# The copy of the shared rotated keys behind the copy of the maxima, and their projection one step earlier

### Which function is being tuned?

```python
q = (x @ Wqa @ Wqb).reshape(b, n, h, 96)            # 4 batches, 512 tokens, 16 heads
q_nope, q_pe = q[..., :32], q[..., 32:]
ckv = x @ Wkva                                       # 128 compressed + 64 shared rotated
compressed_kv, k_pe = ckv[..., :128], ckv[..., 128:]
kv = (compressed_kv @ Wkvb).reshape(b, n, h, 64)
k_nope, v = kv[..., :32], kv[..., 32:]
k_pe = rope(broadcast(k_pe, h)); q_pe = rope(q_pe)   # the same k_pe for every head
scores = causal(concat(q_nope, q_pe) . concat(k_nope, k_pe)) / sqrt(96)
x = x + (softmax(scores) @ v) @ Wo
x = x + expert_by_token_id(layernorm(x))
x = x + top2_of_8_experts(layernorm(x))
```

### Which lines change?

The projection of the next batch's shared keys (kpe), its rotation on VectorE and the sum on GpSimd move from the third step of a batch to the end of its second. The copies of the rotated keys into KT wait, from the third group on, until the maxima of the group before have landed (s_nr counts 16 for each copy of maxima).

```diff
@@ class ProjectionOrder, step
-        if g == 2 and b + 1 < BATCH:
-            names.append(("kpe", b + 1))
...
         if g == 1 and b + 1 < BATCH:
-            names += [("qa", b + 1), ("ckv", b + 1)]
+            names += [("qa", b + 1), ("ckv", b + 1), ("kpe", b + 1)]
@@ sync
                 if k % NG < 2:
                     sp.wait_ge(s_kpe, k // NG + 1)
+                    if k >= 2:
+                        sp.wait_ge(s_nr, NEG_DONE * k)
                     first = (k % 2) * GROUP
                     sp.dma_start(KT[0:ROPE, first:first + GROUP, :],
                                  kps.unsqueeze(1).to_broadcast([ROPE, GROUP, SEQ])).then_inc(s_kp[k % 2], 16)
@@ gpsimd
-                if gi == 2 and b + 1 < BATCH:
+                if gi == 1 and b + 1 < BATCH:
                     kpe_sum(b + 1)
@@ vector
-                if gi == 2 and b + 1 < BATCH:
-                    rope_kpe(b + 1)
...
                 if gi == 0 and b + 1 < BATCH:
                     copy_odd("xT", b + 1, xT)
+                if gi == 1 and b + 1 < BATCH:
+                    rope_kpe(b + 1)
                 if gi == 1 and b > 0:
                     for t in range(TB):
                         ln2_stats(b - 1, t)
@@ tensor
-                if g == 2 and b + 1 < BATCH:
-                    kpe(b + 1)
                 values(n, 1)
...
                 if g == 1 and b + 1 < BATCH:
                     qa(b + 1)
                     ckv(b + 1)
+                    kpe(b + 1)
```

### What does the profiler show before the change?

How to read it: one execution, slowest core, us unless ns; L and a number is a source line. 1 busy time by engine, 2 the same in 40 slices (tenths; PEclk the granted TensorE clock), 3 DMA queues, 4 the chain that set the end, 5 groups by cost and what they waited for, 6 DMA issues and landing times. The chain is left out here.

```text
span 1102.2 us, 14495 instructions
## 1 busy us (share of the span) xinstructions
PE 961.8 (87%) x3938; PEld 515.1 (47%) x3939; DVE 476.7 (43%) x1250; ACT 314.2 (29%) x596; POOL 377.0 (34%) x353
## 2 busy tenths in 40 slices
PE   4798998899898998999279998399888999999993
PEld 2344454455445553454168887134333444444441
DVE  4556565766767664674722332463552000000000
ACT  1033232323333332333323332133111232332321
POOL 2543344455644363448400000430352223233231
PEclk9798999999999998999679999599998999999997
DMA  7732444334522254553023332352574454554542
GB/s 295 168 85 65 81 87 62 68 71 90 129 59 62 54 128 88 116 144 110 35 95 133 120 129 90 92 166 96 185 268 169 103 95 88 100 87 95 91 80 38
DMA packets 50813, 118.93 MB, mean 108 GB/s; under 512 B 6160, under 2 KB 6160, under 8 KB 48976
## 3 DMA queue, kind: packets, MB, share of 16 engines
q1 hardware_dynamic: 28336, 63.97, 24.8%
q0 software_dynamic: 11216, 29.76, 12.2%
q10 hardware_dynamic: 11216, 24.65, 6.1%
HBM read 47.18 MB, written 50.07 MB: 88 GB/s over the span
## 5 line engine op out<-in xcount | busy, mean ns | idle before, releaser
L784 PE MATMUL scoresT<-QT,KT 97*128 97x128 f32 (+3 forms) x512 | 170.5, 441 | 16.8 <-DMA QT<-negs 14.3
L603 ACT ACTIVATE PT<-scoresT 128x512 f32<-128x512 f32 (+1 forms) x176 | 98.1, 559 | 181.5 <-PE scoresT L786 171.4
L1198 PE MATMUL c_H<-w,c_xT 128*128 x312 | 143.6, 603 | 0.9 <-issue 0.2
L457 DVE CUSTOM_DVE_ANT_0 maxima<-maxima,masked 128x128 f32<-128x128 f32 (+3 forms) x256 | 121.4, 506 | 51.1 <-PE maxima L761 49.4
L1253 DVE TENSOR_TENSOR c_a<-c_H,c_sil 128x256 f32<-128x256 f32 x51 | 21.6, 424 | 224.4 <-ACT c_sil L1234 224.4
L784 PEld LDWEIGHTS scoresT<-QT,KT 97*128 97x128 f32 x512 | 86.2, 192 | 57.1 <-issue 30.4
L1198 PE MATMUL c_Y<-w,c_aT 128*128 (+1 forms) x204 | 96.2, 594 | 1.8 <-ACT c_aT L1240 0.9
L761 PE MATMUL maxima<-KT,QT 96*128 96x128 f32 (+3 forms) x256 | 90.2, 406 | 1.6 <-DVE negmax L457 1.3
L1198 PEld LDWEIGHTS c_H<-w,c_xT 128*128 128x128 f32 x312 | 56.1, 189 | 62.5 <-issue 61.5
L270 POOL TENSOR_TENSOR rot<-rot 128x512 f32<-128x512 f32 x16 | 20.3, 1270 | 167.6 <-DVE rot L438 167.6
L1624 POOL DMA_INDIRECT out<-c_y,tokens_cur x39 | 61.3, 1572 | 39.0 <-POOL tokens_cur L1620 32.6
(11 more groups left out here) (229 smaller groups left out, 1601.2 us busy)
## 6 DMA issues: line engine op xcount, KB each, us to landing
xn<-xs_c SPq DMA_DIRECT2D x39, 288.0 KB, 3.4
xs_c<-pad ACTq DMA_DIRECT2D x36, 288.0 KB, 2.5
QT<-rot SPq DMA_DIRECT2D x32, 256.0 KB, 5.0
w<-in_w SPq DMA_DIRECT2D x8, 1024.0 KB, 5.6
xn<-xs_b SPq DMA_DIRECT2D x19, 256.0 KB, 2.6
ys_b<-xn ACTq DMA_DIRECT2D x19, 256.0 KB, 2.1
xs_b<-pad ACTq DMA_DIRECT2D x18, 256.0 KB, 2.6
w<-in_w SPq DMA_DIRECT2D x9, 512.0 KB, 3.5
```

The lines of the kernel that those rows point to most:

```text
L457: last = v.tensor_tensor_reduce(out=part, in0=part, in1=masked[:, SEQ - w:], scale=1.0, scalar=LOWEST, op0=ALU.add, op1=ALU.max, accum_out ...
L603: a.activation(PT[j][:, heads[0]:heads[-1] + 1, :], ST[i % 2][:, 0:len(heads) * w].rearrange("p (h q) -> p h q", q=w), ACT.Exp).then_inc(s ...
L784: te.matmul(ps[:, x * w:(x + 1) * w], KT[0:QROW + 1, slot, j * P:(j + 1) * P], QT[0:QROW + 1, slot, j * P:], start=(x == 0), stop=False)
L1198: last = self.nc.tensor.matmul(out, l, r, start=(c == 0 and n == 0), stop=(c == chunks - 1 and n == len(terms) - 1))
```

### What were the times without the change?

| what | value |
|---|---|
| median of 3 runs (lowest, highest) | 1109.02 us (1104.52, 1109.18) |
| profiled execution, its span | 1103.95 us, 1102.2 us |
| PE busy | 961.8 us, 87% |
| DVE busy | 476.7 us, 43% |
| ACT busy | 314.2 us, 29% |
| POOL busy | 377.0 us, 34% |
| scoresT, 512 products | 170.5 us, mean 441 ns |
| maxima, 256 products | 90.2 us, mean 406 ns |

### What was predicted before the run?

TensorE was taken to bound the attention stage. The terms, -7.8 - 4.5 + 3 x (2.2 + 0.4 + 1.3) + 3.0 = +2.4 us, were called no change: 1111 us, range 1103 to 1119.

### Did it help?

Run time went up by 0.99%.

The changed kernel took 1118.51 us (median of 6 runs, 1117.68 to 1119.57); beside it the kernel before took 1107.93 us (6 runs, 1104.52 to 1109.18). The ratio is 1.0099, with a 95% interval of 1.0078 to 1.0120: about 1% slower. Ratios are formed from the runs of one comparison that were not disturbed, so they need not equal the quotient of the medians. The forecast was 1111 us, "no change"; the measured time lies at the upper end of the range that went with it (1103 to 1119 us), on the side that was given 3 chances in 10.

The account below looks back on a forecast made before the run.

Parts of the forecast that it names:

- That TensorE's wait for the maxima's copy at each batch's first step falls from 3.9 to 1.3 us, and the clock behind it is given back: First steps, TensorE: three long waits each lose 2.6 us (7.8 in all), and restored clock gives 1.5 us each (4.5).
- a remaining stall: Next batch's first step: TensorE still stalls about 0.4 us for the shared copy, counted three times.
- That the fourth step opens with a wait of 1.3 us for the maxima's copy and one of some 2.2 us for the shared keys: Each batch's fourth step, TensorE: new waits of 1.3 us and some 2.2 us, each counted three times.
- That VectorE's rotation, put ahead of the layer-norm statistics, delays TensorE by 1.5 us in two batches: VectorE: rotation waits up to 3.6 us for the projection; 1.5 us reaches TensorE in two batches, 3.0 us in all.
- the sum, which priced no low clock behind the new waits and none in the last step: Whole kernel: -7.8 - 4.5 + 3 x (2.2 + 0.4 + 1.3) + 3.0 = +2.4 us, called no change.
- the sentence on the slower side: Fourth steps' stalls lower the clock and statistics cost more, 3 x 1.5 + 3 us: about 1119 us; slower given 0.3.
- the forecast's +2.4: Whole kernel: net change of +2.4 us after all terms, called no change; within 0.5% given 0.5.
- That at worst it would be about 1119 us: Whole kernel: strongest way to the slower side, 3 x 1.5 + 3 us more, about 1119 us.
- the 4.5 us for the clock in the fourth steps: Slower side: two stalls around the fourth step's start lower TensorE's clock there too, 3 x 1.5 us.
- the 3 us for statistics that cost more than allowed: Slower side: layer-norm statistics cost the maxima 3 us more than allowed.

### Why was the prediction only half right?

A step's stretch runs here from the moment the scores of the step before are done to the moment its own are done; the tail runs from the last moment so marked to the first load of the expert blocks. One product of 128x512 is two instructions in the trace, called a pair.

The main cause: moving the projection of the shared keys one step earlier took away the work behind which the maxima's copy landed, and that cost more than the held-back copy won. With the wait for the landing alone the kernel took 1095.74 us against 1102.02 before (ratio 0.9945, 0.9921 to 0.9968); with the move on top, that is with the whole change, it took 1114.19 us, against 1102.34 before; with the move alone 1130.39 us, against 1102.02. Between the wait alone and the whole change lie 19.1 us from the second step's mark to the last one (354.2 against 373.3 us in their traces), and they lie in the third steps (+13.7) and fourth steps (+5.0); the first steps are alike (+0.3).

- *That TensorE's wait for the maxima's copy at each batch's first step falls from 3.9 to 1.3 us, and the clock behind it is given back:* right. The gain forecast there was 11.1 us, 1.2 us for a remaining stall taken off; the three steps became 11.7 us shorter, with stalls of 0.8 us left. The shared copy on the sync engine's queue had delayed the small copy on ScalarE's: with nothing changed but that copy held back, the longest wait fell from 3.9 to 1.5 us. The Trainium skill says in "DMA: Bandwidth & Descriptors", section "Issuing engines are not separate DMA queues", that transfers of different issuing engines run on the same 16 DMA engines and interleave; the fall of that wait agrees.
- *That the fourth step opens with a wait of 1.3 us for the maxima's copy and one of some 2.2 us for the shared keys:* right, 1.3 and 1.9 to 2.0 us. The landing (4.9 us after its issue) was sized from a row of before, 4.8 us; less the 2.8 us from the step's start to the first maxima product that gives 2.0 us, and the 2.2 us stood without a further reason.
- *That VectorE's rotation, put ahead of the layer-norm statistics, delays TensorE by 1.5 us in two batches:* right in size. The third steps of those batches grew by 5.1 us where the moved projection is 3.6; with the rotation put behind the statistics they took 34.69 instead of 36.4 us. The fourth steps behind them then took 31.4 to 31.5 instead of 29.8 us, so the whole kernel shows no clear gain from it (1113.17 us, 1105.75 to 1116.61).
- *The step that failed is the sum, which priced no low clock behind the new waits and none in the last step.* It gave the clock back at the first steps and charged nothing at the fourth, where the same kind of wait was being made; the low clock there stood only in the sentence on the slower side, at 3 x 1.5 us. Measured were 1.6 to 1.8 us in two fourth steps of one trace and in all three of another, so 3.5 to 5.2 us. That these are the clock was shown by filling the waits with products that nobody reads: fourth steps 28.0 to 28.1 instead of 29.8 us, granted clock 1.00 instead of 0.94 over 30 us there, and 1107.11 instead of 1114.19 us for the whole kernel. In the last step, which was not thought of at all, both traces of the change have a further 3.5 us of low clock (tail 81.1 instead of 77.6 us). With the fourth steps' 3.5 us the forecast's +2.4 becomes +5.9, and with the tail's +9.4; measured were +10.6 us.
- *That at worst it would be about 1119 us:* the measured 1118.51 us lies close to it, in part by luck. Of the 7.5 us between forecast and worst case, the 4.5 us for the clock in the fourth steps came (3.5 to 5.2 us); the 3 us for statistics that cost more than allowed did not, and the tail's 3.5 us stand in their place.

In five of the six fourth steps of two traces of the change, TensorE fell from 2.4 to 1.2 GHz behind two waits of 1.3 and 1.9 to 2.0 us with 3 us of work between them: in one of them a pair of 128x512 took 1.91 us, and 1.02 us in a place 4.6 us later. In the sixth the clock stayed at 1.00 behind waits of 1.29 and 1.86 us, and in the other trace it fell behind the same two. The Trainium skill tells in "TensorE: Matmul & The Clock Gate", section "HAM oscillation — how this bites in real kernels", that waits for DMA between bursts of products bring the engine back to the lower rate, and the products after them start slow; five of those six steps agree.

What stays open: 1.6 of the 10.6 us, which none of these stretches holds. And whether the tail's 3.5 us belong to the change. Every kernel here has the same gap of 1.6 us in the last step, unless products fill it. A low clock followed it in both traces of the change, in that of the wait alone, in that with the rotation behind the statistics, and in that of the kernel before shifted by 6.0 us of idle products (tails of 81.0 to 81.2 us). It did not follow in the one trace of the kernel before (77.64 us) and in that of the move alone (77.48 us), which has the moved work and the gap too. So the tail is not made by the order of work alone, and how often the kernel before has the long one in runs without a trace is not known; its runs beside the experiments spread over 9 to 10 us.

### What carries over to other kernels?

Before work is moved out of a step, look what lands behind it: 3.6 us of projection were no cost in the third step, since the maxima's copy needed that time. Of a change in two parts, each part deserves a run of its own: here one alone gains 6.3 us, the other alone costs 28.4 us. And a wait on TensorE of 1 to 2 us, or a pair of them, is priced at its length plus the slow products that can follow it, some 1.7 us here in five cases of six; where a wait can't be removed, products that nobody reads can be put into it.

### What did the hardware show that was not expected?

- A gap of 1.6 us in the otherwise busy last step was followed by full clock in two traces (tails of 77.5 and 77.6 us) and by the low clock in five (81.0 to 81.2 us), though the work of that step was the same in all of them. PE in the changed kernel and in the kernel before, 8 us from the end of that gap on (windows; the clock is behind the busy time):

```profile
520.00:528.00 8.00, 8.00 (x25) 0.57 0.66 225
```

```profile
514.00:522.00 8.00, 8.00 (x61) 1.00 0.65 223
```

In both PE counts as busy throughout, but it ran 25 instructions in the one and 61 in the other, which had run the same 25 in its first 4.7 us: the busy share does not tell the two apart, the clock column does.
- Products put into the waits made the kernel 7.1 us faster (1107.11 against 1114.19 us), although nothing reads what they make.
- With VectorE's rotation put behind the layer-norm statistics the third step of the second batch was 1.7 us shorter than in the changed kernel, and the fourth step behind it 1.65 us longer, at a lower clock (0.72 instead of 0.86 between 280 and 292 us). The two waits in it were the same, 1.3 and 2.0 us; why the clock stayed low for longer is not shown.
